# Message stage of a graph network: a second PSUM room for messages, edge products in halves, the remainder kept in the message bank

## The edit

The message gets two rooms of two banks in PSUM, used by turns; `p_hid` and `p_edge` shrink to one bank of 512 columns each, and the products into them and the steps that read them go by halves of a group. The tile `below` goes away: the remainder is written over the message in PSUM, and the second and third part are taken from there. The third part is one subtraction over the group instead of four. TensorE's order in a slot becomes hidden half, message half, hidden half, message half, pieces, edge half, window half, edge half, window half.

```diff
-    below = sb("below", [P, 2, SPAN, P], FP32)
-    p_hid, p_edge, p_msg = (pb(n, [P, SPAN * P], FP32) for n in ("p_hid", "p_edge", "p_msg"))
+    p_hid, p_edge = (pb(n, [P, 512], FP32) for n in ("p_hid", "p_edge"))
+    p_msg = [pb(f"p_msg{i}", [P, SPAN * P], FP32) for i in range(2)]
...
     def message(g):
-        return p_msg[:, edges_of(g)].rearrange("p (j f) -> p j f", f=P)
+        return p_msg[g % 2][:, edges_of(g)].rearrange("p (j f) -> p j f", f=P)
...
+            def hid_half(g, h):
+                if h == 0:
+                    pe.wait_ge(attr_arrived[g % SPAN_LOADS], 16 * (g // SPAN_LOADS + 1))
+                wait_for(pe, hid_ready, 2 * g + h)
+                own = slice(h * m.A, (h + 1) * m.A)
+                nc.tensor.matmul(p_hid[:], t.We1[own, :], attr[own, g % SPAN_LOADS, :], start=True, stop=True).then_inc(hid_summed, 1)
+
+            def message_half(g, h):
+                pe.wait_ge(gated_ready, 2 * g + h + 1)
+                if h == 0:
+                    wait_for(pe, low_ready, g - 1)
...
+            def edge_half(g, h):
+                own = slice(h * 512, (h + 1) * 512)
+                pe.wait_ge(hid_ready, 2 * g + h + 1)
+                wait_for(pe, gated_ready, 2 * g + h)
+                nc.tensor.matmul(p_edge[:], t.We2[:], hid[:, g % SPAN_HIDS, own], start=True, stop=True).then_inc(edge_summed, 1)
...
+                for h in range(2):
+                    for g in groups(s, 0):
+                        hid_half(g, h)
+                    for g in groups(s, SPAN_MSG_LAG):
+                        message_half(g, h)
                 for k, step in pieces_at[s]:
...
+                for h in range(2):
+                    for g in groups(s, 1):
+                        edge_half(g, h)
+                    for g in groups(s, SPAN_WIN_LAG):
+                        window_sums(g, h, s)
...
                 for g in groups(s, SPAN_MSG_LAG + 1):
                     act.wait_ge(rest_ready, g + 1)
-                    nc.scalar.copy(part(g, 1), below_of(g)).then_inc(middle_ready, 1)
+                    nc.scalar.copy(part(g, 1), message(g)).then_inc(middle_ready, 1)
                 for g in groups(s, 0):
-                    act.wait_ge(hid_summed, g + 1)
-                    wait_for(act, edge_summed, g - SPAN_HIDS + 1)
-                    nc.scalar.activation(hid[:, g % SPAN_HIDS], p_hid[:], ACT.Relu, bias=t.be1[:, 0:1]).then_inc(hid_ready, 1)
+                    hid_half(g, 0)
                 for g in groups(s, SPAN_WIN_LAG - 1):
                     one_hots(g)
+                for g in groups(s, 0):
+                    hid_half(g, 1)
...
                 for g in groups(s, SPAN_MSG_LAG + 1):
                     dve.wait_ge(middle_ready, g + 1)
-                    for j in range(0, tiles_of(g), SHORT):
-                        own = slice(j, min(j + SHORT, tiles_of(g)))
-                        last = nc.vector.tensor_tensor(part(g, 2)[:, own], below_of(g)[:, own], part(g, 1)[:, own], ALU.subtract)
-                    last.then_inc(low_ready, 1)
+                    nc.vector.tensor_tensor(part(g, 2), message(g), part(g, 1), ALU.subtract).then_inc(low_ready, 1)
...
                 for g in groups(s, 1):
-                    dve.wait_ge(gate_ready, g + 1)
-                    dve.wait_ge(edge_summed, g + 1)
-                    wait_for(dve, msg_summed, g - SPAN_GATEDS + 1)
-                    nc.vector.scalar_tensor_tensor(gated[:, g % SPAN_GATEDS, :], p_edge[:], t.be2[:, 0:1],
-                                                   gate[:, g % SPAN_GATES], ALU.add, ALU.mult).then_inc(gated_ready, 1)
+                    gated_half(g, 0)
                 for g in groups(s, SPAN_MSG_LAG):
                     dve.wait_ge(high_ready, g + 1)
-                    wait_for(dve, low_ready, g - 1)
-                    nc.vector.scalar_tensor_tensor(below_of(g), message(g), 0.0, part(g, 0), ALU.max, ALU.subtract).then_inc(rest_ready, 1)
+                    nc.vector.scalar_tensor_tensor(message(g), message(g), 0.0, part(g, 0), ALU.max, ALU.subtract).then_inc(rest_ready, 1)
+                for g in groups(s, 1):
+                    gated_half(g, 1)
```

More of the change, by code:

```diff
@@ L1685, in edges_of, with tiles_in @@
         return slice(0, tiles_of(g) * P)
-    def below_of(g):
-        return below[:, g % 2, 0:tiles_of(g), :]
     def message(g):
-        return p_msg[:, edges_of(g)].rearrange("p (j f) -> p j f", f=P)
+        return p_msg[g % 2][:, edges_of(g)].rearrange("p (j f) -> p j f", f=P)
+    def tiles_in(g, h):
+        return range(h * SPAN // 2, min((h + 1) * SPAN // 2, tiles_of(g)))
     def part(g, i):
@@ L1718, in load_group @@
                 own = g % SPAN_LOADS
-                wait_for(sp, hid_summed, g - SPAN_LOADS + 1)
+                wait_for(sp, hid_summed, 2 * (g - SPAN_LOADS + 1))
                 sp.dma_start(attr[:, own], d["span_attr"][g]).then_inc(attr_arrived[own], 16)
@@ L1756, in open_block, with window_sums @@
                         pe.wait_ge(side.u_ready, k + 1)
[L1758 to L1761, removed]
+            def hid_half(g, h):
[8 more added lines that the diff above has]
+                    wait_for(pe, low_ready, g - 1)
+                last = None
+                for j in tiles_in(g, h):
+                    last = nc.tensor.matmul(p_msg[g % 2][:, j * P:(j + 1) * P], gated[:, g % SPAN_GATEDS, j * P:(j + 1) * P], t.Wm_e[:],
+                                            start=True, stop=True)
+                if h == 1:
+                    last.then_inc(msg_summed, 1)
+            def edge_half(g, h):
[3 more added lines that the diff above has]
+                nc.tensor.matmul(p_edge[:], t.We2[:], hid[:, g % SPAN_HIDS, own], start=True, stop=True).then_inc(edge_summed, 1)
+            def window_sums(g, h, s):
+                if h == 0:
+                    pe.wait_ge(low_ready, g + 1)
+                    pe.wait_ge(hot_ready, g + 1)
+                last = None
+                for j in tiles_in(g, h):
                     b = plan.block_of[g * SPAN + j]
@@ L1767, in window_sums @@
                                             start=g * SPAN + j == begin, stop=g * SPAN + j == end - 1)
-                last.then_inc(win_summed, 1)
+                if h == 1:
+                    last.then_inc(win_summed, 1)
             for s in range(plan.slots):
@@ L1816, in one_hots, with hid_half @@
                 nc.scalar.activation(own, own, ACT.Relu, bias=t.ones_col[:, 0:1], scale=-1.0).then_inc(hot_ready, 1)
+            def hid_half(g, h):
+                own = slice(h * 512, (h + 1) * 512)
+                act.wait_ge(hid_summed, 2 * g + h + 1)
+                wait_for(act, edge_summed, 2 * (g - SPAN_HIDS) + h + 1)
+                nc.scalar.activation(hid[:, g % SPAN_HIDS, own], p_hid[:], ACT.Relu, bias=t.be1[:, 0:1]).then_inc(hid_ready, 1)
             clear_to = m.N + P - m.TILES
@@ L1835, in _ @@
                     act.wait_ge(when_arrived[g % SPAN_LOADS], 16 * (g // SPAN_LOADS + 1))
-                    wait_for(act, gated_ready, g - SPAN_GATES + 1)
+                    wait_for(act, gated_ready, 2 * (g - SPAN_GATES + 1))
                     nc.scalar.activation(gate[:, g % SPAN_GATES], when[:, g % SPAN_LOADS], ACT.Sigmoid,
@@ L1891, in add_block, with gated_half @@
                 nc.vector.tensor_tensor(sums[:, nodes], sums[:, nodes], win[b % 2][:, 0:P], ALU.add).then_inc(block_added, 1)
+            def gated_half(g, h):
+                own = slice(h * 512, (h + 1) * 512)
+                dve.wait_ge(gate_ready, g + 1)
+                dve.wait_ge(edge_summed, 2 * g + h + 1)
+                wait_for(dve, msg_summed, g - SPAN_GATEDS + 1)
+                nc.vector.scalar_tensor_tensor(gated[:, g % SPAN_GATEDS, own], p_edge[:], t.be2[:, 0:1],
+                                               gate[:, g % SPAN_GATES, own], ALU.add, ALU.mult).then_inc(gated_ready, 1)
             own_places(0)
```

## The computation

```python
ef = jax.nn.relu(edge_attr @ We1 + be1) @ We2 + be2
tw = jax.nn.sigmoid(ts @ Wt + bt)
ef = ef * tw
combined = jnp.concatenate([x[row], ef], axis=1)
msg = jax.nn.relu(combined @ Wn1 + bn1) @ Wn2 + bn2
out = jax.ops.segment_sum(msg, col, num_segments=x.shape[0])
return out + x
```

## Baseline

| what | value |
|---|---|
| median of three runs | 7867.11 us (7864.79 to 7884.57) |
| profiled execution, its own time | 7882.65 us |
| its span | 7881.0 us |
| PE busy, share of the span | 5987.7 us (76%) |
| DVE busy | 4860.4 us (62%) |
| ACT busy | 3780.1 us (48%) |
| POOL busy | 5733.1 us (73%) |
| message stage, first to last gather start | 3908.1 to 7850.8 us |
| 7000 to 7500 us: PE, DVE, ACT, POOL busy | 382.54, 270.50, 415.45, 379.08 us |
| 7000 to 7500 us: granted TensorE clock | 0.87 |

### Its profile

How to read it: one execution, slowest core, us unless ns; L and a number is a source line. 1 busy time by engine, 2 the same in 40 slices (tenths; PEclk the granted TensorE clock), 3 DMA queues, 4 the chain that set the end, 5 groups by cost and what they waited for, 6 DMA issues and landing times. The chain is left out here.

```text
span 7881.0 us, 109150 instructions
## 1 busy us (share of the span) xinstructions
PE 5987.7 (76%) x32520; PEld 3927.2 (50%) x32520; DVE 4860.4 (62%) x9745; ACT 3780.1 (48%) x6514; POOL 5733.1 (73%) x5857
## 2 busy tenths in 40 slices
PE   5778888888768788887677777777777777777777
PEld 4555555555545555565444444444444444444444
DVE  8999888888745555555365455555555555555555
ACT  2111121222120000000177777777888888888887
POOL 7777776666547777777577777777777777777776
PEclk8888998999879989898788888888888888888888
DMA  4466777887768898898644444444444444444443
GB/s 123 145 208 227 241 258 257 288 286 269 258 206 301 299 307 299 299 313 301 207 131 133 129 134 130 135 133 132 133 134 134 134 133 136 133 138 137 135 134 105
DMA packets 651285, 1524.09 MB, mean 193 GB/s; under 512 B 162961, under 2 KB 346917, under 8 KB 643014
## 3 DMA queue, kind: packets, MB, share of 16 engines
q1 hardware_dynamic: 463491, 1133.19, 42.7%
q0 software_dynamic: 187200, 383.76, 17.2%
HBM read 1374.92 MB, written 141.47 MB: 192 GB/s over the span
## 5 line engine op out<-in xcount | busy, mean ns | idle before, releaser
L1709 POOL DMA_INDIRECT messages_rows<-y_d,src_idx x3125 | 2991.6, 957 | 1001.5 <-issue 944.4
L1112 POOL DMA_INDIRECT sum_x_rows<-in_x,sum_x_edges x1525 | 1577.4, 1034 | 628.1 <-issue 434.4
L1112 POOL DMA_INDIRECT sum_z_rows<-z_d,sum_z_edges x1200 | 1162.7, 969 | 488.2 <-issue 345.4
L1787 PE MATMUL messages_p_msg<-Wm_e,messages_gated 128*128 128x128 f32 x6250 | 1009.9, 328 | 511.0 <-DVE messages_below L1926 510.5
L1787 PEld LDWEIGHTS messages_p_msg<-Wm_e,messages_gated 128*128 128x128 f32 x6250 | 934.3, 237 | 889.3 <-issue 888.0
L1916 DVE TENSOR_TENSOR messages_p_msg<-messages_p_msg,messages_rows 128x1024 f32<-128x1024 f32 x391 | 481.3, 1231 | 1172.0 <-DMA messages_rows<-y_d,src_idx 930.3
L1216 PE MATMUL sum_x_build<-sum_x_key_hot,sum_x_low_hot 128*128 128x490 bf16 (+2 forms) x2900 | 831.2, 373 | 300.3 <-DVE sum_x_counts L1412 289.9
L1307 ACT CAST sum_x_hot<-sum_x_hot 128x320 bf16<-128x320 f32 x305 | 139.7, 458 | 1739.8 <-DVE sum_x_hot L976 1739.8
L1812 ACT ACTIVATE messages_hot<-iota,rel 128x128 bf16<-128x128 f32 x3125 | 950.2, 389 | 0.0
L1236 PE MATMUL sum_z_p_loaded<-sum_z_split,sum_z_counts 128*128 128x384 bf16 x2744 | 799.3, 350 | 161.5 <-DMA sum_z_split<-z_parts_d 156.2
L1799 PE MATMUL messages_p_edge<-messages_hid,We 128*128 128x512 f32 x1564 | 804.2, 640 | 0.0
(11 more groups left out here) (274 smaller groups left out, 9251.5 us busy)
## 6 DMA issues: line engine op xcount, KB each, us to landing
sum_x_split<-x_parts_d SPq DMA_DIRECT2D x392, 675.5 KB
sum_z_split<-z_parts_d SPq DMA_DIRECT2D x392, 675.5 KB
messages_when<-in_edge_weight SPq DMA_DIRECT2D x391, 512.0 KB, 4.1
messages_attr<-in_span_attr SPq DMA_DIRECT2D x391, 256.0 KB
counts_d<-sum_x_counts SPq DMA_DIRECT2D x392, 224.0 KB
sum_z_counts<-counts_d SPq DMA_DIRECT2D x56, 1568.0 KB
messages_rows<-y_d,src_idx POOLq DMA_INDIRECT x3125
sum_x_rows<-in_x,sum_x_edges POOLq DMA_INDIRECT x1525
```

Source lines behind the costliest of these rows:

```text
L1112: nc.gpsimd.indirect_dma_start(out=rows[:, s % depth, j, :], out_offset=None, in_=table, in_offset=bass.IndirectOffsetOnAxis(ap=edges[:, b ...
L1709: nc.gpsimd.indirect_dma_start(out=rows[:, g % SPAN_DEPTH, j, :], out_offset=None, in_=d["y"], in_offset=bass.IndirectOffsetOnAxis(ap=src_ ...
L1787: last = nc.tensor.matmul(p_msg[:, j * P:(j + 1) * P], gated[:, g % SPAN_GATEDS, j * P:(j + 1) * P], t.Wm_e[:], start=True, stop=True)
```

## Expected

GpSimd's gathers, issued one behind the other in the message stage, were taken to set the time. 7867 - 30 us of gather stretch gives about 7837 us; the forecast was 7838 us, range 7820 to 7872 us.

## On the chip

The edit hardly moved the run time (-0.37%).

The kernel after takes 7836.7 us, the median of 17 runs (7823.88 to 7858.73), against 7868.73 us in 17 runs of the kernel before (7843.35 to 7884.66). The ratio is 0.9963, with a 95% interval of 0.9956 to 0.9970: faster by 0.37%, some 29 us by the ratio and 32 us by the medians. The profiled execution took 7826.39 us, its span is 7824.7 us.

The account below looks back on a forecast made before the run.

Parts of the forecast that it names:

- GpSimd's gathers set the end: Message stage: GpSimd issues 3125 gathers one behind the other, 3908 to 7851 us, some 10.06 us per group of eight.
- waits between the other engines: Message stage: VectorE's waits for rows and TensorE's for the message bank follow GpSimd's pace; the addition holds GpSimd 7.6 us.
- the stretch beside the third part's subtraction: Line 1910, reading two SBUF tiles: gathers beside it take 1.18 us, against 0.94 us beside line 1926, which reads PSUM.
- three quarters of the gathers' whole stretch of 41 us: Message stage: 30 us of the 41 us by which mean gathers exceed median ones was put down to line 1910.
- the start of the stage and the node pieces: Message stage: some of the gathers' stretch beyond the 30 us was said to belong here; no separate size given.
- A microsecond or two gained in the drain behind the last gather: End of the message stage: four short subtractions becoming one was to save a microsecond or two behind the last gather.
- the second room and the halves give nothing by themselves: Message stage: they shorten chains that do not set the end, so by themselves they were to gain nothing.
- The way to a slower end: TensorE stands behind an edge-product half waiting for VectorE, which waits for rows; end near 7950 us; slower overall 0.08.
- The prediction's 10.3 us a group for this case: Message stage: if TensorE's longer chain brings a group to 10.3 us, 391 groups were to end near 7950 us.

## Review

### Why the prediction was right

The main cause of the measured outcome: VectorE's subtraction of the third part read two SBUF tiles, and the gathers that GpSimd issued beside it took longer. The change takes the larger operand from PSUM, and all 3125 gathers together fall from 2991.6 to 2953.4 us. GpSimd issues them one behind the other and is the path that sets the end, so the median time fell by 32.0 us, from 7868.73 to 7836.7 us. Three runs pin it: with that subtraction and its SBUF tile put back and everything else of the change kept, the kernel took 7872.69 us, the time of before; with four more subtractions a group, whose result nothing uses, added to the kernel after it took 7875.64 us where they read two SBUF tiles, and 7846.19 us where the larger operand came from PSUM.

Point by point:

- That GpSimd's gathers set the end, and that waits between the other engines do not: right for both kernels. VectorE's addition held GpSimd for 7.6 us before and 4.3 us after. A group of eight took 8 x (957 + 305) ns = 10.1 us before, where the prediction had 10.06 us.
- That the stretch beside the third part's subtraction goes away: right. Of the kernel before, 231 gathers between 4010 and 7770 us took over 1.00 us and 229 of them overlap that subtraction; of the kernel after, none that overlaps it did.
- The size: the prediction took three quarters of the gathers' whole stretch of 41 us, 30 us, and left the rest to the start of the stage and the node pieces. That was too small for the gathers, which gave 38.2 us. Between 4010 and 7770 us, 35 us of stretch lay beside the subtraction, over the whole stage 37 us, and next to nothing beside the node pieces: the gathers that do not overlap the subtraction took 944 ns on the mean before and after. At the start of the stage a few long gathers stay, the longest of 3.7 us before and 3.0 us after.
- A microsecond or two gained in the drain behind the last gather: wrong. The drain went from 30.2 to 32.3 us, because VectorE came to the last addition 2.3 us later behind the last gather; from that addition on, where the one subtraction stands for the short ones, it gained 0.2 us. The sum 7867 - 30 = 7837 us leaves this term out, and the forecast stands 1 us above the sum. The two misses leave 38.2 - 2.1 = 36 us, in the two profiled executions; the medians give 32 us and the ratio 29 us (24 to 35 us), so that part of the closeness of 7838 us to 7836.7 us is chance.
- That the second room and the halves give nothing by themselves: right by the time: with them alone the kernel took 1.0006 (0.9994 to 1.0018) of the time before. But the prediction called them chains that do not set the end and left it there. With the remainder kept in the one message bank and no second room, the gathers were as short as after, 945 ns, and the kernel took 7883.89 us, ratio 1.0022: the next message product then waits for the third part, and that chain fell behind the gathers, above all in the first 20 groups, which took 11.74 us each. So the rooms and halves together are what lets the shorter gathers count. Which of the two is needed was not tried apart.
- The way to a slower end, TensorE standing behind the half of the edge products that waits for VectorE: the wait is there, 436.2 us between 4000 and 7700 us, and VectorE's addition waits 629.9 us for TensorE in place of 207.8 us. It did not reach the end: the additions came every 9.99 us a group (from the 20th to the 380th group), as fast as eight gathers with their pauses, 8 x (945 + 305) ns = 10.0 us, and GpSimd was held for 4.3 us in all. (The prediction's 10.3 us a group for this case would have ended, from 3908 us on and with the drain of 30 us, near 7965 us and not 7950 us.)

### What to carry to other kernels

When one engine issues without a pause, look at the spread of its instruction, not only at its waits: a mean above the median, with the long ones beside one line of another engine, is time on the path that no wait shows. Then change where that line reads from, and check that the room it now holds longer does not close a slower chain; here the move alone lost 0.22%, and gained 0.37% with the second room. A producer with a deep ring hides such a chain until the end, so compare the drain behind its last instruction as well.

### What the runs showed of the hardware

Two SBUF inputs of a VectorE subtraction (fp32 minus bf16) lengthen indirect gathers that GpSimd issues beside it, from 944 ns to 999 ns on the mean in the kernel before and to 1.23 us at the longest with the added subtractions from SBUF, and a PSUM input in place of one of them does not: 944 ns on the mean after. The Trainium skill, page "SBUF — State Buffer", section "Who interferes with whom", states that a VectorE instruction with two SBUF inputs contends with a GpSimd instruction that reads SBUF, and that one with at most one SBUF input does not (outside VectorE's two-port modes): the traces agree on both. The same section infers that such a `tensor_tensor` would leave the making of a DMA's descriptors alone. By that inference alone the gathers would have kept their length; here they did not. Whether the inference itself fails is not shown, because a gather also takes its indices from the SBUF tile `src_idx`.

It is the start of a gather that is held. Of the 642 gathers of the kernel before that overlap the subtraction between 4010 and 7770 us, 385 started while a subtraction ran: they took 1036 ns on the mean, and all 229 over 1.00 us are among them. The other 257 started before the subtractions did and took 944 ns on the mean, 949 ns at the most. A gather's stretch grows with what is left of the subtraction running at its start: 21 to 73 ns with 150 to 200 ns left, 173 to 221 ns with 300 to 350 ns left. By these figures the gather is held from its start until some 130 ns before the recorded end of the subtraction then running (an estimate from them). Whether what is held is the reading of the indices is not shown, and one long SBUF subtraction in place of four was not tried.

VectorE's side shows it less: between 4000 and 7700 us the added subtractions last 389 to 497 ns with the SBUF operand and 390 to 426 ns with the PSUM operand, with medians of 418 and 414 ns.

TensorE's granted clock in the stage rose and the end did not follow it. Windows of 4000 to 7700 us (width; busy us and count of PE, PEld, DVE, ACT, POOL; granted clock; DMA share; GB/s), kernel before:

```profile
4000.00:7700.00 3700.00, 2767.98 (x12570) 1693.25 (x12571) 1946.33 (x3035) 2985.75 (x5056) 2805.58 (x2936) 0.87 0.45 134
```

kernel after:

```profile
4000.00:7700.00 3700.00, 3139.46 (x12744) 1618.17 (x12744) 1958.90 (x2323) 3090.13 (x5502) 2796.65 (x2965) 0.94 0.45 136
```

and the kernel with rooms and halves alone:

```profile
4000.00:7700.00 3700.00, 3118.59 (x12582) 1610.67 (x12581) 2011.30 (x3395) 3066.45 (x5437) 2806.14 (x2934) 0.93 0.44 134
```

With the work in halves TensorE is busy for more of a stretch of the same length, 3139.46 and 3118.59 us in place of 2767.98 us, and the clock granted is nearer the upper of its two levels, 2.4 GHz (1.00) and 1.2 GHz (0.50): 0.94 and 0.93 in place of 0.87. (The stretch from 7000 to 7500 us alone has 0.86 in the kernel before.) The last of the three kernels has that clock and the time of the kernel before. What tells them apart is the last count of each row: 2965 gathers in 3700 us after, 2934 and 2936 in the other two.
